# Attention's tokens kept together in each expert's rows, their tiles listed first, and the attention's sums added in eight transfers beside the later pairs

### Which function is being tuned?

```python
xn = _layernorm(x)
# attention: segments of W_SEG = 512, every R = 4th token, M = 128 per segment, H = 16 heads
xi = xn.reshape(b, s, 512, c)[:, :, 0::4, :]
q, k, v = split(einsum(xi, w_in) + b_in)
p = softmax(where(causal, q @ k / sqrt(dh), -1e9))
oi = (p @ v) @ w_out + b_out           # zero for the other three tokens of four
# experts: E = 32, hidden 64
routed = argmax(xn @ router_w.T + router_b)
y = relu(relu(xn @ w1[routed] + b1[routed]) @ w2[routed] + b2[routed])
return x + attention + y
```

### Which lines change?

The rows of an expert are no longer in the order of the tokens: tokens of attention (every fourth) go to one side of a middle row, the other tokens to the other side, so that counting runs in two lists (`oh` has a slot more, and each batch a second sum). The table lists the tiles that hold attention's tokens first (at most 47), then the rest; the number of tiles is the same. The padding now lies where later rows overwrite it, so the fills are issued ahead of b2, w_in and w_out, and the scatters of the first stage wait for them. The two transfers that add `att` become eight: seven behind the scatters of seven pairs, and the last one behind all scatters' issue.

```diff
-SHARE = NTOK + 2 * P
+LOW = NTOK // R
+MID = LOW * (R - 1) + 2 * P
+SHARE = 2 * LOW + MID
 NROW = E // 2 * SHARE
...
+ADDED_AT = {30: (0, 4), 32: (4, 8), 34: (8, 10), 37: (10, 12), 40: (12, 13), 44: (13, 14), 47: (14, 15)}
+assert min(ADDED_AT) >= (LOW // P + E - 1 + 1) // 2 + NB
...
             load_x(2)
+            load_x(3)
+            sp.wait_ge(pool_set, POOL_PAD)
+            for fill in (rows_share[:, LOW:LOW + P, :], rows_share[:, LOW + MID - P:LOW + MID, :]):
+                sp.dma_start(fill.rearrange("g p c -> p g c"), pad[:, None, :].broadcast_to([P, E // 2, ROW]))\
+                    .then_inc(pads_out, 16)
             for u in range(3):
                 sp.dma_start(b2_s[u * E:(u + 1) * E, :], b2).then_inc(w_exp_in, 16)
             sp.dma_start(b1_s[:, :], b1).then_inc(w_exp_in, 16)
             sp.dma_start(w_in_s[:, :, :], w_in).then_inc(w_attn_in, 16)
             sp.dma_start(w_out_s[:, :, :], w_out).then_inc(w_attn_in, 16)
-            for k in range(3, NSEG):
+            for k in range(4, NSEG):
                 load_x(k)
-
-            sp.wait_ge(pool_set, POOL_ALL)
-            for guard in (rows_share[:, 0:P, :], rows_share[:, SHARE - P:SHARE, :]):
-                sp.dma_start(guard.rearrange("g p c -> p g c"), pad[:, None, :].broadcast_to([P, E // 2, ROW]))\
-                    .then_inc(pads_out, 16)
 
             sp.wait_ge(meta_done, 1)
             for u in range(4):
                 sp.wait_ge(rows_out[u], 16 * (T // 4))
-            sp.wait_ge(pads_out, 32)
...
+            pool.wait_ge(pads_out, 32)
             for b, batch in enumerate(BATCHES):
...
+            def add(i0, i1):
+                pool.wait_ge(att_done, i1)
+                pool.dma_start(att_rows[:, i0:i1, :], att[:, i0:i1, :], accum_op=ALU.add).then_inc(added, 16)
 
             pool.wait_ge(again_done, 1)
             for n in range(NPAIR):
...
                                             in_=yb[:, s, t, :], in_offset=None, bounds_check=NTOK - 1,
                                             oob_is_err=False).then_inc(scattered[s], 16)
 
+
+                if n in ADDED_AT:
+                    add(*ADDED_AT[n])
+
+            add(NSEG - 1, NSEG)
             for s in range(NB):
                 pool.wait_ge(scattered[s], 32 * (NPAIR // NB))
-            pool.wait_ge(att_done, NSEG - 1)
-            pool.dma_start(att_rows[:, 0:NSEG - 1, :], att[:, 0:NSEG - 1, :], accum_op=ALU.add).then_inc(added, 16)
-            pool.wait_ge(att_done, NSEG)
-            pool.dma_start(att_rows[:, NSEG - 1:NSEG, :], att[:, NSEG - 1:NSEG, :], accum_op=ALU.add)\
-                .then_inc(added, 16)
-            pool.wait_ge(added, 32)
+            pool.wait_ge(added, 16 * (len(ADDED_AT) + 1))
...
-                dve.tensor_tensor(oh[:, u, 1:n + 1, :], rank[:, None, :].broadcast_to([P, n, E]),
-                                  first[:, 0:n, None].broadcast_to([P, n, E]), ALU.is_equal).then_inc(oh_done, 1)
+                ns = n // R
+                dve.tensor_tensor(oh[:, u, 1:n + 1, :].rearrange("p (r s) e -> p r s e", s=ns),
+                                  rank[:, None, None, :].broadcast_to([P, R, ns, E]),
+                                  first[:, 0:n].rearrange("p (s r) -> p r s", r=R)[:, :, :, None]
+                                  .broadcast_to([P, R, ns, E]), ALU.is_equal).then_inc(oh_done, 1)
                 dve.wait_ge(oh_done, b + 1)
                 if b >= 1:
                     dve.wait_ge(rank_psum, b)
-                with nc.allow_low_precision(reason="counts of at most 64, which bf16 holds exactly"):
-                    dve.reduce_sum(oh[:, 1 - u, 0, :], oh[:, u, 0:n + 1, :].rearrange("p t e -> p e t"), AX.X)\
+                behind = R * len(BATCHES[b + 1]) + 1 if b + 1 < len(BATCHES) else 1
+                with nc.allow_low_precision(reason="counts of at most 48, which bf16 holds exactly"):
+                    dve.reduce_sum(oh[:, 1 - u, 0, :], oh[:, u, 0:ns + 1, :].rearrange("p t e -> p e t"), AX.X)
+                    dve.reduce_sum(oh[:, 1 - u, behind, :], oh[:, u, ns + 1:n + 2, :].rearrange("p t e -> p e t"), AX.X)\
                         .then_inc(acc_done, 1)
...
+                step(dve.tensor_copy(tot[:, :, :].rearrange("p u e -> p (u e)"), Y[:, 1, 0:2 * E]))
+                dve.tensor_tensor(down[:, :], tot[:, 0, :], sign, ALU.mult).then_inc(dsp, 1)
                 ds[0] += 1
-                step(dve.tensor_scalar(til_i[:, :], cnt_i[:, :], 7, None, ALU.arith_shift_right))
-                step(dve.tensor_copy(til[:, :], til_i[:, :]))
...
+                step(dve.tensor_tensor(til[:, 1, :], til[:, 1, :], til[:, 0, :], ALU.subtract))
+                til_flat = til[:, :, :].rearrange("p u e -> p (u e)")
+                step(dve.tensor_tensor_scan(cum[:, :], til_flat, til_flat, 0.0, ALU.add, ALU.max))
                 step(dve.tensor_scalar(past[:, :], cum[:, :], part[:, 0:1], None, ALU.is_le))
...
+                step(dve.reduce_sum(tile_of[:, :], facts2[:, :, :], AX.X))
+                dve.tensor_scalar(ohte[:, :], iota[:, :], tile_of[:, 3:4], None, ALU.is_equal).then_inc(rowj_done, 1)
...
+                ns = n // R
                 pe.matmul(to, before[:, :], oh[:, u, 1:n + 1, :].rearrange("p t e -> p (t e)"), start=True, stop=False)
-                pe.matmul(to.rearrange("p (t e) -> p t e", e=E), onesb[0:3, :],
-                          ebase_b[:, None, :].broadcast_to([3, n, E]), start=False, stop=False)
-                for t in range(n):
-                    last = pe.matmul(to[:, t * E:].rearrange("p (t e) -> p t e", e=E), onesb[:, :],
-                                     oh[:, u, t:t + 1, :].broadcast_to([P, n - t, E]), start=False, stop=t == n - 1)
+                pe.matmul(to.rearrange("p (r s e) -> p r s e", r=R, e=E), onesb[0:3, :],
+                          ebase_b[:, :, None, :].broadcast_to([3, R, ns, E]), start=False, stop=False)
+
+                def count(slot, t0, t1, stop=False):
+                    return pe.matmul(to[:, t0 * E:t1 * E].rearrange("p (t e) -> p t e", e=E), onesb[:, :],
+                                     oh[:, u, slot:slot + 1, :].broadcast_to([P, t1 - t0, E]), start=False, stop=stop)
+
+                for t in range(ns):
+                    count(t, t, ns)
+                count(n + 1, ns, n)
+                for t in range(ns + 1, n):
+                    last = count(t, t, n, stop=t == n - 1)
                 last.then_inc(rank_psum, 1)
```

More of the change, by code:

```diff
@@ L62, in build @@
         iota = sb("iota", [P, 3 * E])
+        iota2_i = sb("iota2_i", [P, 2 * E], I32)
+        iota2 = sb("iota2", [P, 2 * E])
         rank = sb("rank", [P, E], BF16)
@@ L70, in build @@
         heads2 = sb("heads2", [P, 2])
-        ebase_f = sb("ebase_f", [3, E])
-        ebase_b = sb("ebase_b", [3, E], BF16)
+        ebase_f = sb("ebase_f", [3, R, E])
+        ebase_b = sb("ebase_b", [3, R, E], BF16)
         experts_s = sb("experts_s", [P, 2, E])
@@ L104, in build @@
         first = sb("first", [P, 8])
-        oh = sb("oh", [P, 2, 9, E], BF16)
+        oh = sb("oh", [P, 2, 10, E], BF16)
         chosen = sb("chosen", [P, 8, E])
@@ L108, in build @@
         pos_i = sb("pos_i", [P, T], I32)
[L110 to L117, removed]
-        full = sb("full", [P, E])
-        ohte = sb("ohte", [P, 3 * E])
[L120 to L128, removed]
+        tot = sb("tot", [P, 2, E])
+        cnt_i = sb("cnt_i", [P, 2, E], I32)
+        til_i = sb("til_i", [P, 2, E], I32)
+        til = sb("til", [P, 2, E])
+        cum = sb("cum", [P, 2 * E])
+        offs = sb("offs", [P, 2 * E])
+        past = sb("past", [P, 2 * E])
+        tv0 = sb("tv0", [P, 1])
+        tv = sb("tv", [P, 1])
+        ohv = sb("ohv", [P, 2 * E])
+        full = sb("full", [P, E])
+        down = sb("down", [P, E])
+        first_row = sb("first_row", [P, E])
+        skip = sb("skip", [P, 2, E])
+        local = sb("local", [P, 2, E])
+        signed = sb("signed", [P, 2, E])
+        facts = sb("facts", [P, 4, 2, E])
+        facts2 = sb("facts2", [P, 4, 2 * E])
+        tile_of = sb("tile_of", [P, 4])
+        ohte = sb("ohte", [P, 3 * E])
         shift = sb("shift", [2, P])
@@ L214, in build @@
         dsp = sem("dsp")
-        te_done = sem("te_done")
         rowj_done = sem("rowj_done")
@@ L273, in _ @@
             sp.dma_start(r_b_s[:, :], r_b).then_inc(w_rout_in, 16)
-            sp.dma_start(ebase_f[:, :], ebase).then_inc(const_in, 16)
+            sp.dma_start(ebase_f[:, :, :], ebase).then_inc(const_in, 16)
             sp.dma_start(experts_s[:, :, :], experts[None, :, :].broadcast_to([P, 2, E])).then_inc(const_in, 16)
@@ L334, in _ @@
             step(pool.memset(eps[:, :], EPS))
+            step(pool.memset(pad[:, :], 0.0))
             step(pool.memset(ident[:, :], 0.0))
@@ L339, in _ @@
             assert done[0] == POOL_IDENT
-            step(pool.memset(oh[:, 0, 0, :], 0.0))
+            step(pool.iota(pad[:, D + 2:D + 3].bitcast(I32), [[0, 1]], base=FAR, channel_multiplier=0))
```

(83 more changed lines are left out.)

### What does the profiler show before the change?

One profiled execution on the slowest core, in us unless ns is written; L12 is line 12 of the kernel. 1 busy time (PEld: TensorE's weight loads), 2 busy tenths in 40 slices (PEclk: granted clock), 3 DMA queues, 4 the chain that ended last, 5 costly groups with the idle time before them and its releaser, 6 DMA issues.

```text
span 410.8 us, 9740 instructions
## 1 busy us (share of the span) xinstructions
PE 312.3 (76%) x2803; PEld 226.3 (55%) x2803; DVE 240.1 (58%) x1101; ACT 245.8 (60%) x851; POOL 181.5 (44%) x244
## 2 busy tenths in 40 slices
PE   0684775776867296999999999999999999998300
PEld 0463553564555164767666676767666676766200
DVE  4666877778675734466556656566566656665100
ACT  3347677657767035676776776676767776677100
POOL 4443073462554740144455444544545454545430
PEclk9999889889889657899999999999999999999955
DMA  6999921121211225555555555555555655550084
GB/s 179 327 358 335 255 95 48 70 79 40 92 65 67 104 81 137 148 162 156 150 156 147 169 170 143 175 165 157 172 152 170 180 153 163 162 134 5 2 128 77
DMA packets 59074, 58.82 MB, mean 143 GB/s; under 512 B 9498, under 2 KB 54663, under 8 KB 59020
## 3 DMA queue, kind: packets, MB, share of 16 engines
q1 hardware_dynamic: 49260, 39.19, 33.6%
q0 software_dynamic: 9760, 19.00, 15.1%
HBM read 34.93 MB, written 27.41 MB: 152 GB/s over the span
## 4 chain that ended last, share of the span: by engine, by line
PE 41%; DVE 23%; ACT 16%; issue 12%; POOL 2%; DMA 1%; DVEq 0%; POOLq 0%; ACTq 0%
PE S L975 7%; DVE probs L601 6%; ACT probs L756 5%; PE S L983 4%; ACT probsT L765 4%; PE B L996 4%; PE B L1008 4%; PE Y L933 3%; PE X L918 3%; PE B L953 3%; ACT xn L708 3%; PE B L956 3%; PE X L908 3%; DVE st L430 2%; DVE kblk L585 2%
## 5 line engine op out<-in xcount | busy, mean ns | idle before, releaser
L407 POOL DMA_INDIRECT out<-xin,sidx x96 | 94.4, 984 | 123.2 <-DVE xin L577 102.7
L756 ACT ACTIVATE probs<-probs,nmax 128x128 f32<-128x128 f32 x256 | 100.1, 395 | 50.6 <-DVE nmax L601 50.6
L391 POOL DMA_INDIRECT rows<-xin,pos_i x64 | 61.8, 966 | 72.7 <-DVE pos_i L505 55.6
L601 DVE CUSTOM_DVE_ANT_0 probs<-S,causal 128x128 f32<-128x128 f32 x256 | 58.6, 284 | 26.4 <-PE S L975 25.9
L731 ACT ACTIVATE xT<-X 128x512 f32<-128x512 f32 x48 | 28.7, 597 | 37.7 <-PE X L908 36.4
L756 ACT ACTIVATION_READ_ACCUMULATOR probs<-probs,nmax 128x1 f32 x256 | 49.2, 192 | 0.0
L975 PE MATMUL S<-kblk,qT 32*128 32x256 f32 x256 | 37.5, 411 | 12.0 <-ACT qT L745 11.9
L983 PE MATMUL S<-ident,probs 128*128 128x128 f32 x256 | 44.4, 299 | 0.4 <-ACT probs L756 0.4
L983 PEld LDWEIGHTS S<-ident,probs 128*128 128x128 f32 x256 | 29.9, 148 | 17.2 <-issue 15.9
L765 ACT ACTIVATE probsT<-S 128x512 f32<-128x512 f32 x64 | 37.4, 584 | 1.0 <-PE S L983 0.8
L568 DVE TENSOR_SCALAR xin<-xin 128x256 f32<-128x256 f32 x96 | 36.1, 417 | 0.0
(11 more groups left out here) (146 smaller groups left out, 530.2 us busy)
## 6 DMA issues: line engine op xcount, KB each, us to landing
xin<-rows SPq DMA_DIRECT2D x96, 129.5 KB, 2.3
xin<-in_w SPq DMA_DIRECT2D x192, 64.0 KB
xin<-in_x SPq DMA_DIRECT2D x16, 512.0 KB, 8.9
rows<-pad SPq DMA_DIRECT2D x2, 2072.0 KB, 20.5
out<-att POOLq DMA_DIRECT2D x1, 1920.0 KB, 14.4
out<-xin,sidx POOLq DMA_INDIRECT x96, 2.8
rows<-xin,pos_i POOLq DMA_INDIRECT x64, 2.6
w_in_s<-in_w_in SPq DMA_DIRECT2D x1, 768.0 KB, 4.2
```

Source lines behind the costliest of these rows:

```text
L391: pool.indirect_dma_start(out=rows[:, :], out_offset=bass.IndirectOffsetOnAxis(ap=pos_i[:, n:n + 1], axis=0), in_=xin[:, k, r, :], in_offs ...
L407: pool.indirect_dma_start(out=out_rows[:, :], out_offset=bass.IndirectOffsetOnAxis(ap=sidx[:, s, t:t + 1], axis=0), in_=yb[:, s, t, :], in ...
L601: last = dve.tensor_tensor_reduce(probs[:, 4 * j + m, :], S[j][:, m * P:(m + 1) * P], causal[:, :], 1.0, HIGH, ALU.add, ALU.min, nmax[:, h ...
L756: last = act.activation(probs[:, 4 * j + m, :], probs[:, 4 * j + m, :], ACT.Exp, scale=-1.0, bias=nmax[:, h:h + 1], accum_out=psum[:, i % ...
```

### What were the times without the change?

| what | value |
|---|---|
| time, median of 3 runs | 413.32 us (412.02 to 414.56) |
| the profiled execution: own time, span | 412.51 us, 410.8 us |
| busy: TensorE, VectorE, ScalarE, GpSimd | 312.3, 240.1, 245.8, 181.5 us |
| moved by the DMA engines, in slices of 10.3 us from the start | 179, 327, 358, 335, 255, 95 GB/s |
| granted TensorE clock in 0:40, 40:60, 120:170, 170:380 us | 1.00, 0.83, 0.75 to 0.77, 1.00 |
| SyncE issues x's third segment, b2 and b1, w_in, w_out, x's other 13 segments, the two fills | 6.14, 6.73, 8.78, 9.25, from 9.72, from 28.01 us |
| scatters of the first stage and of the second: median from issue to landing | 2.6, 2.8 us |

### What was expected?

The prediction took two stretches to carry the kernel: a front chain of ScalarE, VectorE and TensorE through the segments, and a tail of GpSimd alone. Sum: 413.3 - 8 + 7.5 + 1.5 = 414.3 us; predicted 414, range 405 to 420.

### Did it help?

The kernel now needs 0.75% more time.

The changed kernel takes 416.61 us (median of 11 runs, 415.32 to 417.76), the kernel before 413.27 us on the same chips; the ratio is 1.0075, with a 95% interval of 1.005 to 1.0099. It is slower by 3.3 us. The small difference is what is left of two large ones: a loss of about 15 us at the front and a gain of about 12 us at the tail.

A forecast was written before the change was run, and what follows sets the result against it.

The forecast's parts named there:

- The front, forecast 7.5 us: Front: fills ahead of b2, w_in and w_out start TensorE's bias products 7.5 us later, with all engines behind them.
- the sizing of the fills: Front, load queue: two fills of 2,072 KB take about 12.5 us at the 330 GB/s of those slices.
- the copies of b2 on GpSimd end about then too: Front, GpSimd: the copies of b2 end about when w_out lands, near 28 us.
- the bias products need the copies: Front, TensorE: the bias products, at 20.50 us before, need both w_out and GpSimd's copies of b2.
- That all engines stand behind the biases and nothing is regained: After the bias products: all engines stand behind them in order, so the 7.5 us count in full in the sum.
- Lists and tables, forecast 1.5 us: Each batch's second counting sum and a longer chain of table steps on VectorE add 1.5 us.
- The tail, forecast 8 us: End of kernel: only segments 14 and 15 left, end about 11 us earlier, less about 3 us: gives 8.
- That GpSimd limits it: Tail: GpSimd is itself the limit, so the sum issued after pair 44 pushes the last scatters by about 3 us.
- That the earlier sums cost nothing: Pairs before the tail: the earlier attention sums fall into GpSimd's idle time and cost nothing.
- The way to the other side: Fills sharing queues delay biases only 2 or 3 us, tail gives 11: about 406 us; faster by over 1% had 0.30.

### Why was the prediction nearly right, with two wrong terms?

The forecast was 414 us, the likeliest case no change that counts; measured were 416.6 us against 413.3. Its mechanism, a loss at the front against a gain at the tail, was the right one. Both were forecast too small, by 7 and by 4 us, and that these errors largely cancelled is luck.

**Main cause.** The two padding fills (2 x 2,072 KB) that the change issues ahead of the expert biases and the attention weights hold up the whole front by about 15 us, and this is more than the 12 us that the tail gains. With the fills alone put back behind all loads of x, the changed kernel took 401.5 us, 15.1 us less and 11.6 us less than the kernel before. With only the fills moved ahead in the kernel before, that took 428.5 us, 15.5 us more. With one of two fills ahead the changed kernel took 408.9 us. Against this stands the gain from the attention's sums: with these alone put back behind all scatters the changed kernel took 428.8 us, so moving them saves 12.2 us. In steps from the kernel before to the changed one these are 413.1 + 15.5 (fills) + 0.3 (lists and tables) - 12.2 (sums) = 416.7 us. Such a chain of runs always closes; that the fills cost 15.5 us in the kernel before and 15.1 in the changed one is the independent evidence.

**The front, forecast 7.5 us, measured 14.6.** It was forecast and measured at the bias products, TensorE's product of the attention's bias with w_out, behind which all engines stand. The step that failed is the sizing of the fills: 12.5 us at 330 GB/s, the rate of slices in which the DMA engines mostly load x (by this rate 4,144 KB are rather 12.9 us). Measured by when the copies of b2 could start (GpSimd splits the experts' second bias into three parts once all expert biases have landed), with no and with two fills ahead (13.07 and 31.28 us), they cost 18.2 us, as if 4,144 KB moved at 233 GB/s. Of this, 13.2 us are SyncE's issue of the last expert bias (at 8.99 and 22.17 us), which is held behind the fills, and 5.0 its longer way to landing (4.0 and 9.05 us). The rate was taken from other transfers than those that were moved; where the fills moved alone, behind all loads of x, it was 261 GB/s.

The rest is a serial piece that was taken as parallel: "the copies of b2 on GpSimd end about then too", that is, when w_out lands. They begin only when the last expert bias has landed (31.2 us) and take 3.7 us, and TensorE starts behind them at 35.13, not at 28. The forecast also says that the bias products need the copies. In the code they read w_out and the attention's bias, not b2; they stand behind the copies because TensorE waits there for all of GpSimd's setup at once. w_out landed at 33.4 us, also far behind the forecast 28, so this wait costs at most 1.7 us more; a kernel without it was not run.

The kernel hid part of the loss: in the changed kernel with no fill ahead the copies ended at 16.83 us and the biases started at 20.75, so the first 3.9 us of delay cost nothing. The Trainium skill ("DMA: Bandwidth & Descriptors", Queues, rings and completion order) says that each DMA engine consumes the descriptors of one ring in order; the trace agrees: the 8 KB of expert bias landed 9.05 us after their issue behind the fills, 2.8 before the change.

**That all engines stand behind the biases and nothing is regained: right.** The delay was 14.6 us at the biases, 15.75 at the first sum of the pairs (VectorE adds x to the first pair's result) and 15.73 at the last. It can also grow on the way: with one fill ahead it was 7.0 us at the biases and 9.6 at the first sum of the pairs; why was not found.

**Lists and tables, forecast 1.5 us: too much.** These are the second counting sum of each batch and the longer tables on VectorE. The kernel with lists and fills but the old tail took 0.3 us longer than the kernel before with the fills alone moved. On VectorE the tables end 1.2 us later than in that one, measured from the last batch's positions, but the first sum of the pairs comes only 0.6 us later: the rest is taken up by other waits.

**The tail, forecast 8 us, measured 12.2.** That GpSimd limits it was right: the last scatter comes later behind VectorE's last sum, put down to the attention's sum issued behind pair 44, but by 1.25 us, not by 3. From the last scatter's start to the end it is 11.1 us, not 24.5, so 13.5 are saved. The forecast had 11, though its own terms (two issues of about 2 us, 2.5 to land, 5.1 behind) add up to 12.0; both issues together took 1.88 us. That the earlier sums cost nothing was right too: 211.33 us from the first to the last sum of the pairs, 211.35 before, and 211.38 with the attention's sums put back.

**The way to the other side** that was named, fills and weights sharing the queues so that the delay shrinks to 2 or 3 us, did not occur: the biases were 14.6 us late, and the delay grows with the fills ahead (7.0 us with one).

**Open:** why the fills are slower per byte. In 20 to 30 us the DMA engines were as busy as before (1.09 and 1.08) at 229 in place of 357 GB/s. Where nothing but fills moved, it was 261 GB/s against 349 for loads of x. The fills write rows of 1,036 bytes to DRAM, the loads read rows of 1,024 from it; whether direction or row size matters was not tried. Nor is it known why the two fills cost 18.2 us in front, when 4,144 KB at 261 GB/s are 16.3. The Trainium skill (the same page, How a descriptor splits into AXI transactions) says that a descriptor that does not start on a 256-byte boundary also fetches the unused bytes from the boundary below it, which costs extra beats; it tells this of reads, and no run here separates alignment from the direction of the transfer.

### What carries over to other kernels?

Here a bulk transfer moved ahead in a queue delayed the small loads behind it, an 8 KB bias by 18.2 us; so ask which engine waits for the first small thing behind, and what serial work comes after its landing. Price a moved transfer by rows of that very transfer, not by the rate of others. In the kernel before, 40 to 50 us was the stretch in which mostly fills moved, at 286 GB/s; by it both take 14.8 us, nearer than 12.5, though still short of the 18.2 that they cost. When a change yields nothing, split it: here one half of it was worth 12 us and the other cost 15, and they could be had apart (401.5 us with the fills put back). Untried is the small loads ahead of the fills, with the fills still ahead of x.

### What did the hardware show that was not expected?

Accumulating transfers of 1,792 KB in all (14 of the 16 segments) into DRAM, beside a stage that keeps the DMA engines busy for 0.55 of the time, cost that stage nothing measurable (211.33 us against 211.35 before and 211.38 with the sums put back); the DMA share rose to 0.68. Fills of 1,036-byte rows moved 261 GB/s by themselves with the DMA engines fully busy, where loads of x moved about 350. SyncE's own issue was held for 7.77 us behind two fills, before a transfer of 32 KB.
